# Ten chunks shared seven to three between ScalarE and VectorE, a plain fp32 first layer, and a reordered tail

## The edit

`OWNER` gives ScalarE seven chunks and VectorE three, and `sums` has seven parts where it had six. A tile's adds become two `early` ones of 1024 columns and four `merge` ones of 512, 512, 256 and 128; the last three stand between the scalings of VectorE's first chunk of the next tile. All seven chunks of the first layer are one fp32 matmul with unsplit operands; the steps `ph` and `pl` are gone. In the tail the first two chunks (8 of 40 values of m) of the third layer are fp32 and unsplit, and TensorE's dense work that needs nothing of the last tile's sum stands before `make_G`.

```diff
-OWNER = "ADAADAADAD"
+OWNER = "AADAADAADA"
-PLACE = (0, 1, 2, 4, 5, 3)
-EARLY_AT = 7
+PLACE = (0, 1, 2, 4, 5, 3, 6)
+EARLY_AT, EARLY = 8, 2
-NS = 3
+N4 = 2
-MERGE_AT = 1
+MERGE_AT = (0, 1, 2, 3)
...
             def early(T, par):
+                t = sums[par]
                 dve.wait_ge(s_yA, NA * (T + 1) + 5)
-                nc.vector.tensor_tensor(sums[par][:, BANK:3 * BANK], sums[par][:, BANK:3 * BANK],
-                                        sums[par][:, 4 * BANK:6 * BANK], ALU.add).then_inc(s_early, 1)
+                nc.vector.tensor_tensor(t[:, BANK:3 * BANK], t[:, BANK:3 * BANK], t[:, 4 * BANK:6 * BANK],
+                                        ALU.add).then_inc(s_early, 1)
+                dve.wait_ge(s_yA, NA * (T + 1) + 6)
+                dve.wait_ge(s_chain, STT * (T + 2))
+                dve.wait_ge(s_early, EARLY * (T + 1) + 1)
+                nc.vector.tensor_tensor(t[:, 0:2 * BANK], t[:, 0:2 * BANK], t[:, 2 * BANK:4 * BANK],
+                                        ALU.add).then_inc(s_early, 1)
...
-            def merge(T, par):
-                (one add of 1024 columns, then 512, 256, 128)
+            def merge(T, par, k):
+                t = sums[par]
+                if k == 0:
+                    dve.wait_ge(s_early, EARLY * (T + 2))
+                    nc.vector.tensor_tensor(t[:, 0:BANK], t[:, 0:BANK], t[:, BANK:2 * BANK],
+                                            ALU.add).then_inc(s_merge, 1)
+                elif k == 1:
+                    dve.wait_ge(s_yA, NA * (T + 2))
+                    dve.wait_ge(s_merge, MERGE * (T + 2) + 1)
+                    nc.vector.tensor_tensor(t[:, 0:BANK], t[:, 0:BANK], t[:, 6 * BANK:7 * BANK],
+                                            ALU.add).then_inc(s_merge, 1)
+                else:
+                    n = BANK >> k - 1
...
                                     op0=ALU.mult, op1=ALU.add).then_inc(s_chain, 1)
+                                if rank(c) == 1 and i + 1 in MERGE_AT[1:]:
+                                    merge(T - 1, (tile - 1) % 2, i + 1)
...
-                        if c == MERGE_AT:
-                            merge(T - 1, (tile - 1) % 2)
+                        if c == MERGE_AT[0]:
+                            merge(T - 1, (tile - 1) % 2, 0)
...
-                    if c < NS:
-                        pe.wait_ge(s_pl, k + 1)
-                        nc.tensor.matmul(X1[:, :], w0hi[:, w], lo, start=(c == 0), stop=False)
-                        nc.tensor.matmul(X1[:, :], w0hi[:, w], hi, start=False, stop=False)
-                        nc.tensor.matmul(X1[:, :], w0lo[:, w], hi, start=False,
-                                         stop=(c == NC0 - 1)).then_inc(s_l0, 1)
+                    pe.wait_ge(s_prod, n + 1)
+                    nc.tensor.matmul(X1[:, :], w0[:, c * O:(c + 1) * O], pairs[buf][0:PR, :],
+                                     start=(c == 0), stop=(c == NC0 - 1)).then_inc(s_l0, 1)
...
             over_groups(pe, body)
-            make_G(NTILES - 1, (NTILES - 1) % 2)
+            def first_bank(i):
+                c = NCH - YB + i
+                if OWNER[c] == "A":
+                    pe.wait_ge(s_yA, NA * NTILES + rank(c))
+                else:
+                    pe.wait_ge(s_chain, STT * NTILES + MB * rank(c))
             pe.wait_ge(s_mlp, 8 * 16)
-            pe.wait_ge(s_chain, STT * (NTILES + 1))
-            pe.wait_ge(s_yA, NA * (NTILES + 1))
             pe.wait_ge(s_x1free, NG)
             for i in range(H1 // P):
-                o = slice(i * P, (i + 1) * P)
-                nc.tensor.matmul(Y[i][:, :], w1s[0][:, o], z0[:, :], start=True, stop=False)
-                nc.tensor.matmul(Y[i][:, :], w1cs[:, o], ctxs[:, :], start=False, stop=False)
+                first_bank(i)
+                nc.tensor.matmul(Y[i][:, :], w1cs[:, i * P:(i + 1) * P], ctxs[:, :], start=True, stop=False)
+            for i in range(H1 // P):
+                if i == H1 // P // 2:
+                    make_G(NTILES - 1, (NTILES - 1) % 2)
+                nc.tensor.matmul(Y[i][:, :], w1s[0][:, i * P:(i + 1) * P], z0[:, :], start=False, stop=False)
             pe.wait_ge(s_Gout, NTILES + 2)
+            pe.wait_ge(s_k2, 16)
+            for m in range(N4 * MB):
+                nc.tensor.matmul(X1[:, :], k2s[:, m, :], G[:, m, SB:], start=(m == 0), stop=False)
             for i in range(H1 // P):
                 nc.tensor.matmul(Y[i][:, :], w1s[1][:, i * P:(i + 1) * P], G[:, M, SB:], start=False, stop=False)
-            for m in range(M):
+            for n in range(M - N4 * MB):
...
```

More of the change, by code:

```diff
@@ L47 @@
 ROLLS = M + KC * NC0 - 1
-NH = 3
 NR = 4
@@ L68 @@
 XTOK_AT, PROD_AT, PROD_APART, L0_LAG = 14, 6, 3.6, 7
-SPLIT_LAG = {"ph": 2, "pl": 4}
 X1_LAG = {"x1hi": 1, "x1lo": 2, "z0": 3}
 GATHER_TILES = 3
-MERGE_AT = 1
+MERGE_AT = (0, 1, 2, 3)
 G_AT = 9
@@ L82, in position @@
     kind, c = step[:-1], int(step[-1])
-    if kind in ("l0_", "prod"):
-        return int(PROD_AT + PROD_APART * c) + (L0_LAG if kind == "l0_" else 0)
-    return int(PROD_AT + PROD_APART * c) + SPLIT_LAG[kind]
+    return int(PROD_AT + PROD_APART * c) + (L0_LAG if kind == "l0_" else 0)
 def prep_steps():
     names = ["xtok"]
-    for kind, n in (("prod", NC0), ("ph", NS), ("pl", NS), ("l0_", NC0)):
-        names += [f"{kind}{c}" for c in range(n)]
+    for kind in ("prod", "l0_"):
+        names += [f"{kind}{c}" for c in range(NC0)]
     names += X1_LAG
@@ L106, in chunk @@
     return GPB * NC0 * u + k, k % NR, GPB * NC0 // NR * u + k // NR
[L109 to L115, removed]
 def build(nc, ids, first_row, table, k0a, k0b, k1, k2, ctxT, w1, w1c, b1, w2, b2, w3, ident_in, mask_in,
@@ L150, in build @@
         pairs = [sb(f"pairs{i}", [P, GROUP]) for i in range(NR)]
-        pairs_lo = [over(f"pairs{i}", f"pairs_lo{i}", [P, GROUP], f32r) for i in range(NR)]
-        pairs_hi = [sb(f"pairs_hi{i}", [P, GROUP], f32r) for i in range(NH)]
         x1hi = [sb(f"x1hi{i}", [P, GROUP], f32r) for i in range(2)]
@@ L166, in build @@
         k2s = sb("k2s", [P, M, O])
-        w0hi = sb("w0hi", [PR, NS * O], f32r)
-        w0lo = sb("w0lo", [PR, NS * O], f32r)
-        w0 = sb("w0", [PR, max(NC0 - NS, 1) * O])
+        w0 = sb("w0", [PR, NC0 * O])
         ident = sb("ident", [P, P])
@@ L178, in build @@
         k1raw = over("G", "k1raw", [P, NCH, BANK])
-        w0a, w0b, w0s = (over("G", f"w0{n}", [PR, NC0 * O], skip=4 * (NCH * BANK + i * NC0 * O))
-                         for i, n in enumerate(("a", "b", "s")))
+        w0a, w0b = (over("G", f"w0{n}", [PR, NC0 * O], skip=4 * (NCH * BANK + i * NC0 * O))
+                    for i, n in enumerate(("a", "b")))
         w1s = pairs
@@ L187, in build @@
         k2hi, k2lo = k1hi, k1lo
-        Ghi = x1hi + pairs_hi[0:2]
-        Glo = x1lo + [pairs_hi[2], over("sums1", "Glo3", [P, B], f32r)]
+        Ghi = x1hi + [over("sums1", f"Ghi{i}", [P, B], f32r, skip=4 * B * (i - 2)) for i in (2, 3)]
+        Glo = x1lo + [over("sums1", f"Glo{i}", [P, B], f32r, skip=4 * B * i) for i in (2, 3)]
         h2, ys = G[:, 0:2, 0:B], G[0:1, 2, 0:B]
@@ L210, in build @@
         s_roll = [sem(f"rolled_in{i}") for i in range(NR)]
-        s_prod, s_ph, s_pl, s_l0 = [sem(n) for n in (
-            "products_ready", "high_products_ready", "low_products_ready", "l0_done")]
-        s_w0hi, s_w0lo = sem("w0hi_ready"), sem("w0lo_ready")
+        s_prod, s_l0 = sem("products_ready"), sem("l0_done")
         s_x1hi, s_x1lo, s_x1free = sem("x1_high_ready"), sem("x1_low_ready"), sem("x1_bank_free")
@@ L356, in prep @@
                         "p (j m k) -> p j m k", m=M, k=KC)[:, :, :, 0], ACT.Copy).then_inc(s_xtok, 1)
[L357 to L364, removed]
                 elif step == "x1hi":
@@ L373, in copy_G @@
                     GB[:, 0:MH * SB].rearrange("p (m b) -> p m b", b=SB), ACT.Copy).then_inc(s_Gout, 1)
-            act.wait_ge(s_w0sum, 1)
-            nc.scalar.activation(w0hi[:, :], w0s[:, 0:NS * O], ACT.Copy).then_inc(s_w0hi, 1)
             act.wait_ge(s_const, 32)
@@ L413, in _ @@
             act.wait_ge(s_y, NCH * NTILES)
-            for c in range(NCH):
-                if c == NCH // 2:
-                    copy_G(NTILES - 1)
+            for c in range(N4, NCH):
                 nc.scalar.activation(k2hi[:, c * BANK:(c + 1) * BANK], k2s[:, c * MB:(c + 1) * MB, :],
                                      ACT.Copy).then_inc(s_k2hi, 1)
+            copy_G(NTILES - 1)
             act.wait_ge(s_Gout, NTILES + 2)
-            for m in range(M):
[L421 to L425, removed]
+            for n in range(M - N4 * MB):
+                if n >= len(Ghi):
+                    act.wait_ge(s_l2, n - len(Ghi) + 1)
+                nc.scalar.activation(Ghi[n % len(Ghi)][:, :], G[:, N4 * MB + n, SB:], ACT.Copy).then_inc(s_Ghi, 1)
+            act.wait_ge(s_l2, M - N4 * MB)
             nc.scalar.activation(z2[:, :], X1[:, :], ACT.Copy).then_inc(s_z2s, 1)
@@ L447, in prep @@
```

(66 more changed lines are left out.)

## The computation

```python
x = x0 = e
for k in (k0, k1, k2):                      # k0 [128,40,40], k1 and k2 [128,128,40]
    x = jnp.einsum('bhd,bmd,ohm->bod', x, x0, k)
    outputs.append(jnp.sum(x, axis=-1))     # [512,128] each
h = jnp.concatenate([z, dense_ctx], axis=1) # z: the three outputs, 384 wide; context 16
h = jnp.maximum(h @ W_top1 + b_top1, 0.0)
h = jnp.maximum(h @ W_top2 + b_top2, 0.0)
y = h @ W_top3
```

## The kernel as it stood

| what | before |
|---|---|
| median of three runs | 759.55 us (759.42 to 760.4) |
| the profiled execution | 758.94 us, span 757.0 us |
| TensorE matmul busy | 663.1 us (88%), 2558 instructions |
| TensorE weight load busy | 471.8 us (62%) |
| VectorE busy | 669.6 us (88%), 1607 instructions |
| ScalarE busy | 531.2 us (70%), 1753 instructions |
| GpSimd busy | 279.2 us (37%) |
| chain that ended last, by engine | PE 55%, DVE 27%, issue 10%, ACT 3% |
| first-layer matmuls, fp32 (L575) | 65.7 us, x128 |
| matmuls of G (L582) | 47.1 us, x130, 444 ns each |

### One profiled run, no edit

One profiled execution on the slowest core, in us unless ns is written; L12 is line 12 of the kernel. 1 busy time (PEld: TensorE's weight loads), 2 busy tenths in 40 slices (PEclk: granted clock), 3 DMA queues, 4 the chain that ended last, 5 costly groups with the idle time before them and its releaser, 6 DMA issues.

```text
span 757.0 us, 12101 instructions
## 1 busy us (share of the span) xinstructions
PE 663.1 (88%) x2558; PEld 471.8 (62%) x2558; DVE 669.6 (88%) x1607; ACT 531.2 (70%) x1753; POOL 279.2 (37%) x250
## 2 busy tenths in 40 slices
PE   0389999898989898999889898989898989997998
PEld 0256666666657676766666676767676666673483
DVE  2579999999899999999899999999999999999291
ACT  1266878786677778786778677777768686786293
POOL 6453444545343536353343535353636311010000
PEclk9999999999999999999999999999999999996699
DMA  6421222121213031211212121213021214100000
GB/s 199 113 77 47 68 48 69 43 73 43 75 29 86 17 87 29 57 45 48 70 43 73 42 74 29 86 29 87 16 71 41 56 49 178 46 1 28 0 1 1
DMA packets 56675, 43.04 MB, mean 57 GB/s; under 512 B 37008, under 2 KB 40336, under 8 KB 56353
## 3 DMA queue, kind: packets, MB, share of 16 engines
q1 hardware_dynamic: 51488, 41.08, 17.8%
q0 software_dynamic: 5120, 1.32, 1.7%
HBM read 40.41 MB, written 1.97 MB: 56 GB/s over the span
## 4 chain that ended last, share of the span: by engine, by line
PE 55%; DVE 27%; issue 10%; ACT 3%; DMA 2%; DVEq 2%; POOL 1%; SPq 1%; ACTq 0%
PE Y L608 11%; PE Y L610 11%; PE Y L609 11%; DVE sums L520 11%; PE X L575 7%; DVE sums L476 5%; DVE sums L481 5%; PE GB L582 3%; DVE pairs_lo L453 3%; ACT sums L401 2%; DVE sums L467 2%; PE X L569 2%; PE X L636 1%; PE X L634 1%; PE X L635 1%
## 5 line engine op out<-in xcount | busy, mean ns | idle before, releaser
L401 ACT ACTIVATE sums<-Y,xtok 128x128 f32<-128x128 f32 x1536 | 423.3, 381 | 116.4 <-PE Y L610 115.7
L608 PE MATMUL Y<-k1lo,x1hi 128*128 128x512 f32 x640 | 298.6, 467 | 23.5 <-DVE sums L520 21.5
L520 DVE SCALAR_TENSOR_TENSOR sums<-Y,xtok,sums 128x128 f32<-128x128 f32 x1024 | 285.4, 341 | 12.8 <-ACT sums L401 8.0
L610 PE MATMUL Y<-k1hi,x1lo 128*128 128x512 f32 x640 | 252.8, 395 | 0.0
L609 PE MATMUL Y<-k1hi,x1hi 128*128 128x512 f32 x640 | 252.4, 394 | 0.0
L336 POOL TENSOR_TENSOR diag<-xtok,mask 128x320 f32<-128x320 f32 x64 | 82.5, 1289 | 345.6 <-PE GB L582 345.4
L307 POOL DMA_INDIRECT x0g<-in_table,rows_now x160 | 192.0, 1200 | 42.2 <-issue 38.4
L608 PEld LDWEIGHTS Y<-k1lo,x1hi 128*128 128x128 f32 x640 | 120.2, 188 | 81.8 <-DVE sums L520 44.5
L609 PEld LDWEIGHTS Y<-k1hi,x1hi 128*128 128x128 f32 x640 | 120.6, 188 | 41.0 <-issue 14.4
L610 PEld LDWEIGHTS Y<-k1hi,x1lo 128*128 128x128 f32 x640 | 120.3, 188 | 29.5
L446 DVE TENSOR_TENSOR pairs<-pairs,A 120x512 f32<-120x512 f32 x112 | 76.2, 680 | 7.0 <-DMA pairs<-scratch 7.0
(11 more groups left out here) (74 smaller groups left out, 365.5 us busy)
## 6 DMA issues: line engine op xcount, KB each, us to landing
pairs<-scratch SPq DMA_DIRECT2D x112, 240.0 KB
A<-scratch SPq DMA_DIRECT2D x16, 240.0 KB
k1raw<-in_k SPq DMA_DIRECT2D x1, 2560.0 KB, 10.7
x0g<-in_table,rows_now POOLq DMA_INDIRECT x160
k2s<-in_k SPq DMA_DIRECT2D x1, 2560.0 KB, 8.8
scratch<-x0g SPq DMA_DIRECT2D x96, 20.0 KB, 1.7
pairs<-in_w SPq DMA_DIRECT2D x3, 256.0 KB, 2.8
w2s<-in_w SPq DMA_DIRECT2D x1, 512.0 KB, 4.0
```

What stands on the lines that cost most here:

```text
L401: ins = nc.scalar.activation(sums[tile % 2][:, k * O:(k + 1) * O], Y[(NCH * tile + c) % YB][:, i * O:(i + 1) * O], ACT.Copy, scale=xtok[sl ...
L520: nc.vector.scalar_tensor_tensor(out=chain[tile % 2][:, i * O:(i + 1) * O], in0=Y[(NCH * tile + c) % YB][:, i * O:(i + 1) * O], scalar=xto ...
L608: nc.tensor.matmul(y, hi[:, tok], k1lo[:, cols], start=True, stop=False)
L610: nc.tensor.matmul(y, lo[:, tok], k1hi[:, cols], start=False, stop=True).then_inc(s_y, 1)
```

## On the chip

The kernel now needs 7.1% less time.

| | before | after |
|---|---|---|
| median | 759.48 us | 706.15 us (704.54 to 706.66, 4 runs) |
| ratio | 1 | 0.9292, 95% interval 0.9275 to 0.9309 |
| profiled execution, span | 758.94, 757.0 us | 706.33, 704.4 us |
| first Y matmul of the loop starts | 41.9 us | 41.5 us |
| loop, from there to the end of the last tile's chunks | 643.6 us, 10.06 a tile | 605.2 us, 9.46 a tile |

The kernel became 53 us faster. By the two traces 38.4 us of it lie in the loop, 13.8 in what follows and 0.4 in the start. The end of the loop is, in both traces, the first matmul of G behind the last chunk (L610 before, L574 after), at 685.48 and 646.67 us.

What follows compares the result with a forecast made beforehand. VectorE was taken to set the old loop's pace, and to be level with TensorE after the change. 759.5 us less 42 in the loop, 12 in the tail and 1 at the start gave 704 us, range 690 to 721.

Steps and rivals of the forecast that it cites:

- VectorE sets the pace of the old loop: Loop before the change: a tile took 10.1 us at VectorE's pace, and VectorE waited for little.
- TensorE has a microsecond of slack per tile: Loop before the change: TensorE's unheld chunks started 0.70 us apart, leaving about a microsecond of slack per tile.
- three subtractions fewer per group are 0.5 us a tile, 32 us: Loop: dropping three low-part subtractions per group of four tiles takes 0.5 us a tile from VectorE.
- Seven chunks and three, with one more add, leave VectorE 9.2 us a tile and TensorE the same: Loop: four scalings fewer (1.1 us), subtractions saved (0.5), one add more (0.65) bring VectorE to 9.2 us, level with TensorE.
- a guess about five banks: Loop: two level engines joined by five banks miss their 9.2 us bound, so 9.5 us a tile was taken.
- the 42 us estimated for the loop: Loop: 0.65 us saved in each of 64 tiles, 42 us in all.
- The tail gains 12 us, 9 of them from the clock: Tail: independent work fills TensorE's wait; about 9 us from matmuls at a higher clock, 4 from the wait; 12 counted.
- The start gains 1 us: Start, before the loop: a shorter start saves 1 us.
- The way to a slower kernel: Loop: fp32 first layer, denser adds or lower clock hold chunks back, 10.5 us a tile, 773 us; slower chance 0.03.

## Looking back

### Why the prediction was right, and where a term was off

The kernel took 706.15 us where 704 was forecast. The main cause of the gain is work taken off VectorE at the place where TensorE waited for it: with the fp32 first layer alone put into the old kernel it took 726.5 us, and its loop gave 31.5 of the 38.4 us that the changed kernel's loop takes less. The rest of the loop's gain came with the seven-to-three share and its adds, the rest of the whole from the tail.

How the loop's time is made up shows only tile by tile, so here is each kernel's group of four tiles at full clock (us from one matmul of G to the next; in brackets what TensorE waited for VectorE):

| kernel | second tile | third | fourth | first of the next group | four tiles |
|---|---|---|---|---|---|
| before | 12.0 (2.1) | 10.0 | 9.3 | 9.2 (1.15) | 40.5 |
| before, with the fp32 first layer alone | 9.7 | 10.1 | 9.3 | 9.2 (1.15) | 38.3 |
| after | 9.7 | 10.1 | 9.3 | 8.8 (1.0) | 37.9 |
| after, a tile's last four adds in one block | 9.7 | 10.7 (0.3) | 9.3 | 9.3 (1.4) | 38.9 |
| after, GpSimd's operation cut to a fortieth | 9.7 | 10.1 | 9.3 | 8.4 (0.6) | 37.5 |
| after, VectorE lighter by 0.5 us a tile | 9.7 | 10.1 | 9.3 | 8.3 (0.5) | 37.4 |
| after, TensorE lighter by 0.7 us a tile | 9.2 | 10.4 (0.7) | 8.7 | 9.0 (1.9) | 37.3 |

- **VectorE sets the pace of the old loop, TensorE has a microsecond of slack per tile, and three subtractions fewer per group are 0.5 us a tile, 32 us.** The sum was right, 31.5 us. The mechanism is right in one tile of four and wrong as a statement on all of them. The three subtractions of a group all ran in its second tile, and the whole gain, 2.3 us a group, is there: TensorE waited 2.1 us for them, and VectorE was idle for only 0.3 us of the 12. TensorE's slack was 2.1 us there and 1.15 us in the first tile, and none in the third and fourth: these took 10.0 and 9.3 us before and 10.1 and 9.3 after, whatever was taken off VectorE. The dearer fp32 matmuls (0.86 us between starts, three split ones 0.70) cost 0.1 to 0.15 us in the third tile and nothing that shows elsewhere.
- **Seven chunks and three, with one more add, leave VectorE 9.2 us a tile and TensorE the same; both together come to 9.5 us.** Right in size: 9.46 us a tile, and this part brought the remaining 6.9 us of the loop. The two engines are level, as was said: without its waits TensorE's group is 36.9 us, 9.2 a tile, and VectorE was busy for some 95% of the loop, 9.1 us a tile. The 0.3 us above that was a guess about five banks. What the trace shows in its place is a wait of 1.0 us in one tile of four, the first, and every fourth group 39.3 us long and not 37.9. That wait closes through both engines: TensorE needs chunk 2's bank again for chunk 7, and VectorE empties it only after it has scaled chunk 8 of the tile before and made its adds. Taking half a microsecond a tile off VectorE gave 10 us of 34, as only that first tile could use it. Taking 0.70 us a tile off TensorE gave 3 us of 45; at full clock its groups were 0.6 us shorter, 10 us in all by estimate, and the clock, which fell to 0.50 in eight short stretches of the loop, took most of that back.
- **Where the adds stand** was left out of the sum, which would have been the same for either order. That the kernel had the good one is luck for the forecast. With all four in a block, each dependent on the one before, the kernel took 725.4 us, 19 us more, outside the forecast's range; seven chunks and three would then have been a loss against six and four with the fp32 first layer (a loop of 621.9 against 612.1 us).
- **A collision that wasn't foreseen** worked the other way: the second add of 1024 columns now starts while GpSimd's operation on `diag` still runs and takes 1.63 us, where the first takes 1.22. With GpSimd's operation cut to a fortieth it took 1.24, and the kernel 700.3 us, 5.8 us less. The Trainium skill, GPSIMD Engine Reference, section 1 (Specifications), says that GpSimd shares its SBUF interfaces with VectorE, with contention for VectorE instructions that have two SBUF inputs. These adds have two, and the runs agree: 0.4 us a tile. So of the 42 us estimated for the loop and the 38.4 measured, the collision, 5.8 us by that run, is more than the difference, and smaller errors the other way are hidden in it.
- **The tail gains 12 us, 9 of them from the clock.** Mis-sized a little: it gained 13.8 us by the traces. With the old tail in the changed kernel three executions took 708.6 to 709.8 us at full clock, about 3 us more than with the new one; two took 716.7 and 720.4 us, and the trace of the first has the granted clock at 0.50 to 0.79 for much of 20 us behind a gap of 4.8 us. The kernel before took 757 to 762 us in most executions and 750.2 and 750.8 us in two, whose mean clock was higher (0.995, the others 0.980 to 0.989). So the clock's share in the difference of medians is 7 to 10 us, and it is a matter of chance per execution. The forecast took the low clock of the kernel before for granted. The changed kernel's own executions had 0.995 or more. The Trainium skill, TensorE: Matmul & The Clock Gate, Part 1, describes a gate that is throttled by default and released by activity, with two levels, 1.2 and 2.4 GHz. The rows agree with two levels: the records of the same dense matmuls stood 0.85 us apart at 0.50 in the kernel before and 0.43 us at 1.00 in the kernel after.
- **The start gains 1 us.** 0.4 us in the traces, with the granted clock at 0.50 for 6.8 us of the changed kernel's start; in variants where it stayed up the gain was 1.4 to 2.1 us.
- **The way to a slower kernel**, TensorE's chunks held back by fp32 matmuls or by its clock, didn't come: the mean granted clock stayed at 0.995 or more, and the tiles with fp32 matmuls became at most 0.15 us longer.

### What to carry to other kernels

Before you add up an engine's work per tile, look whether the tiles are alike. Here an average said that VectorE set the pace and TensorE had slack; in truth VectorE held two tiles of four, and TensorE, without any wait, the other two. What a saving on one engine gives is then its size times the share of tiles that this engine holds: half a microsecond a tile off VectorE gave less than a third once VectorE held only one tile of four. Where a tile waits although neither engine is full, look for the ring of buffers between them and shorten what lies on it. Put instructions that don't depend on each other between a chain of dependent ones on an in-order engine, and count the order as a term of its own.

### What the runs showed of the hardware

- On VectorE three dependent adds started 0.10, 0.04 and 0.03 us after the end of the one before, independent instructions 0.08 to 0.09 us ahead of it. The same twelve instructions took 4.34 us with the adds in one block and 3.90 us mixed with scalings; the kernel with the block took 19 us more.
- The granted clock after a gap of 4.5 to 4.8 us of TensorE differs between executions of one program: at means of 0.995 and 0.984 the old kernel's times were 9 to 10 us apart. In its profiled execution the granted clock stayed at 0.50 from 690 to 710 us, with TensorE at work nearly all the time.
- With less work in each tile and waits of up to 2.0 us between its matmuls, TensorE was granted 0.50 in eight short stretches of the loop, and the groups of four tiles that they fell in took 38.4 to 40.9 us, the others 36.7 to 37.3. In the kernel with VectorE lighter, where the longest such wait was 0.9 us, the clock stayed at 1.00 through the loop.
- A VectorE add of 1024 columns that started while a GpSimd multiply ran took 1.63 us on average; one that was already running when the multiply began took 1.22 us.
